# Attention weights of a four-layer graph network: one maximum and minimum read from PSUM, with the keys' factor multiplied into the values

## What was changed

The weight is divided by E1: it becomes min(max(R, ratio), limit) with ratio = E2/E1, in one VectorE operation that reads R from the PSUM bank. E1 is multiplied into the values, and into the column that gives the denominators (`factors`, `values`, `values3`). Nodes without neighbours are found by a product of `limit` with a tiny column (`lone`, `keep`), and the mean of the values is added for them by a product of one row. R's parts are taken as the upper halves of its own words, in two steps. In the third layer the weights become the stationary side. The bias parts move from VectorE to ScalarE and GpSimd. The lists of steps are written anew, in the third layer's end too, and some products of zeros are put at the start and before four steps of TensorE.

```diff
-FILLERS = """"""
+FILLERS = """
+    0:fold_qk=3 0:rows0=2 0:fold_qk3=3 3:attend3=3"""
+HEAD_FILLERS = 9
...
# TensorE
     def attend(g, u):
...
                             mm = pe.matmul(out_bank[:, k:k + GV], Wt[p][:, m, h, n * P:(n + 1) * P], G[p][:, m, h, :],
-                                           start=m == 0, stop=m == NB - 1)
+                                           start=m == 0, stop=m == NB - 1 and h > 0)
+                        if h == 0:
+                            pe.wait_ge(sig.lone_ready, g + 1)
+                            mm = pe.matmul(out_bank[:, 0:GV], alone[0:1, g, n * P:(n + 1) * P], mean_row[0][0:1, p, :],
+                                           start=False, stop=True)
+                def lone(g):
+                    for m in range(NB):
+                        pe.matmul(out_bank[0:1, 0:N], tiny[:, :], limit[g][:, m, :], start=m == 0, stop=m == NB - 1)
+                    for n in range(NB):
+                        for m in range(NB):
+                            pe.matmul(out_bank[:, N + P + n:N + P + n + 1], limit[g][:, m, n * P:(n + 1) * P], tiny[:, :],
+                                      start=m == 0, stop=m == NB - 1)
...
+                    pe.matmul(out_bank[0:1, N:N + P], node_sum[0][:, g:g + 1], Wsum[:, :],
+                              start=True, stop=True).then_inc(sig.lone_done, 1)
                 def attend3(g):
...
-                        for m in range(NB):
-                            for k in range(PAIR):
-                                mm = pe.matmul(out_bank[k * HALF:(k + 1) * HALF, c * N:(c + 1) * N],
-                                               V3[g % 2][:, m, PAIR * c + k, :], Wt3[g % 2][:, m, PAIR * c + k, :],
-                                               start=m == 0, stop=m == NB - 1)
-                def turn_out3(g):
...
+                        for n in range(NB):
+                            for h in range(PAIR * c, PAIR * (c + 1)):
+                                k = (n * H3 + h) * GV3
+                                for m in range(NB):
+                                    pe.matmul(out_bank[:, k:k + GV3], Wt3[p][:, m, h, n * P:(n + 1) * P], V3[p][:, m, h, :],
+                                              start=m == 0, stop=False)
+                                mm = pe.matmul(out_bank[:, k:k + GV3], alone[0:1, g, n * P:(n + 1) * P],
+                                               mean_row[3][0:1, p, h * GV3:(h + 1) * GV3], start=False, stop=True)
# ScalarE
                 def values(g, c):
...
-                    copy_out(count("tensor", "values", g, c), sig.val_done, G[g % 2][:, m, 4 * half:4 * half + 4, 0:P],
-                             bank(g, "values", c)[:, :].rearrange("p (h e) -> p h e", e=P), sig.val_ready)
+                    for k in range(4):
+                        h = 4 * half + k
+                        last = nc.scalar.activation(G[p][:, m, h, 0:P], bank(g, "values", c)[:, k * P:(k + 1) * P],
+                                                    ACT.Copy, scale=G[p][:, m, h, P:GV])
                 def exponentials(g, s):
...
-                    nc.scalar.activation(R_parts[s][p][:, :], logs[0:QROWS, :], ACT.Exp, scale=1.0 - slope[s])
-                    nc.scalar.activation(row_RE[s][p][keys, 1, :], logs[keys, :], ACT.Exp,
-                                         scale=slope[s]).then_inc(sig.E2_done[s], 1)
-                    act.wait_ge(sig.E2_done[s], g + 1)
-                    nc.scalar.activation(logs, logs, ACT.Exp, scale=exponent[s][:, 0:1]).then_inc(sig.row_E_ready[s], 1)
+                    nc.scalar.activation(row_R[s][p][:, :], logs[s][p][0:QROWS, :], ACT.Exp,
+                                         scale=1.0 - slope[s]).then_inc(sig.row_R_ready[s], 1)
-                def edges(g, s, c):
...
-                            last = nc.scalar.activation(weight_buffer[s][p][:, m, h, :],
-                                                        bank(g, f"spread{s}", c)[:, k * N:(k + 1) * N], ACT.Relu,
-                                                        scale=E[s][p][:, m, 0, h:h + 1], bias=nE[s][p][:, m, h:h + 1])
+                def factors(g, s):
...
+                    column = G[p][:, :, :, P] if s == 0 else V3[p][:, :, :, D3]
+                    nc.scalar.activation(ratio[s][p][:, :, :], near[s][p][:, :, :], ACT.Exp, scale=-slope[s])
+                    nc.scalar.activation(column, far[s][p][:, :, :], ACT.Exp, scale=slope[s]).then_inc(sig.factors_ready[s], 1)
# VectorE
-                def bias_parts(g):
...
+                def distances(g, s):
...
+                    nc.vector.tensor_scalar(near[s][p][:, :, :], turned, -NEAR[s], (1 - slope[s]) / slope[s], ALU.max,
+                                            ALU.mult).then_inc(sig.near_done[s], 1)
+                    dve.wait_ge(sig.near_done[s], g + 1)
+                    nc.vector.scalar_tensor_tensor(out=far[s][p][:, :, :], in0=turned, scalar=-FAR[s],
+                                                   in1=near[s][p][:, :, :], op0=ALU.max,
+                                                   op1=ALU.add).then_inc(sig.far_done[s], 1)
                 def weights(g, s, c):
...
-                    dve.wait_ge(sig.edge_done[s], count("scalar", f"edges{s}", g, c))
-                            last = nc.vector.scalar_tensor_tensor(out=w, in0=w, scalar=E[s][p][:, m, 1, h:h + 1],
-                                                                  in1=limit[g][:, m, :], op0=ALU.add, op1=ALU.min)
+                    dve.wait_ge(sig.spread_done[s], count("tensor", f"spread{s}", g, c))
+                    dve.wait_ge(sig.factors_ready[s], g + 1)
...
+                            last = nc.vector.scalar_tensor_tensor(
+                                out=weight_buffer[s][p][:, m, h, :], in0=bank(g, f"spread{s}", c)[:, k * N:(k + 1) * N],
+                                scalar=ratio[s][p][:, m, h:h + 1], in1=limit[g][:, m, :], op0=ALU.max, op1=ALU.min)
+                def values3(g):
...
+                    nc.vector.tensor_tensor(V3[p][:, :, :, 0:D3].rearrange("p m h e -> p (m h) e"),
+                                            bank(g, "values3")[:, 0:N].rearrange("p (k e) -> p k e", e=D3),
+                                            column.broadcast_to([P, NB * H3, D3]), ALU.mult).then_inc(sig.V3_ready, 1)
                 def head_sum(g, group):
...
+                    nc.vector.tensor_tensor(others, others,
+                                            keep_rows[:, g, :].unsqueeze(2).broadcast_to([P, NB, hi - max(lo, 1)]),
+                                            ALU.mult).then_inc(sig.rden_kept, 1)
# GpSimd
                 def split(g, s):
...
-                    nc.gpsimd.tensor_tensor(rest1[s][:, :], R, parts[:, :], ALU.subtract).then_inc(sig.rest1_done[s], 1)
-                    nc.gpsimd.tensor_tensor(part2[s][:, :], R, parts[:, :], ALU.subtract).then_inc(sig.part2_done[s], 1)
...
-                    nc.gpsimd.tensor_tensor(parts[second, :], R[second, :], parts[second, :],
-                                            ALU.subtract).then_inc(sig.second_ready[s], 1)
-                    nc.gpsimd.tensor_tensor(parts[third, :], rest1[s][third, :], part2[s][third, :],
-                                            ALU.subtract).then_inc(sig.parts_ready[s], 1)
+                    nc.gpsimd.tensor_tensor(two_parts, two_parts, upper_half(two_parts),
+                                            ALU.subtract).then_inc(sig.rest_done[s], 1)
+                    pool.wait_ge(sig.rest_done[s], g + 1)
+                    nc.gpsimd.tensor_tensor(low, low, upper_half(low), ALU.subtract).then_inc(sig.parts_ready[s], 1)
```

More of the change, by code:

```diff
@@ L100 @@
-    gpsimd="""
[L101 to L105, removed]
+        0:fold_qk 0:rows0 0:fold_qk3 0:fold_values/0 0:fold_values/1 1:rows0 0:turn_K0 0:values/2 0:values/3
@@ new lines @@
+    gpsimd="""
+        0:limits 0:split0 0:sum_weights 3:limits 1:split0 2:split0 0:own_terms 0:x_terms 0:bias_rest 3:split0
+        1:own_terms 0:residual0 1:x_terms 0:rsqrt/T 2:x_terms 0:bias1 1:residual0 1:rsqrt/T 3:x_terms 0:rsqrt/C
+        1:rsqrt/C 0:rms 2:rsqrt/T 2:own_terms 3:own_terms 2:bias1 0:bias2 1:bias2 3:residual0 3:rsqrt/T 2:rsqrt/C 1:rms
+        3:bias1 0:rsqrt/D 2:rms 3:rsqrt/C 1:rsqrt/D 3:rms 0:split3 3:bias2 2:rsqrt/D 1:split3 3:rsqrt/D 2:split3
+        0:rsqrt/F 1:residual3 3:split3 1:rsqrt/F 2:rsqrt/F 3:rsqrt/F""",
@@ L208, in bank_read @@
             s = int(name[-1])
-            return [(self.edge_done[s], count("scalar", f"edges{s}", g, *args))]
+            return [(self.weight_ready[s], count("vector", f"weights{s}", g, *args))]
         if name == "hidden2":
@@ L307, in gnn_stack @@
         heads, slope = {0: H0, 3: H3}, {0: A0, 3: A3}
[L309 to L312 removed]
+        logs = {s: two(f"logs{s}", [KROW + heads[s], N]) for s in (0, 3)}
+        row_R = {s: two(f"row_R{s}", [QROWS, N]) for s in (0, 3)}
         kmax = {s: two(f"kmax{s}", [KROW + heads[s], 1]) for s in (0, 3)}
```

(115 more changed lines are left out.)

315 lines of the change are left out of this document (152 added, 163 removed).

## The program it belongs to

```python
def layer0(x, adj):                     # 8 heads of 128, slope 0.01
    v = heads(x @ fc_w + fc_b)
    e = leaky_relu(v @ q_w + q_b + T(v @ k_w + k_b) + (1 - adj) * -1e9, 0.01)
    return sigmoid(merge(softmax(e) @ v) @ fp_w + fp_b + x)
def layer1(x, adj):
    return relu(((1 + eps) * x + adj @ x) @ W1 + b1) @ W2 + b2
def layer2(x, adj):
    h = rmsnorm((eps * x + adj @ x) @ W1 + b1) * w
    return silu(h) @ W2 + b2
def layer3(x, adj):                     # 4 heads of 32, slope 0.2
    h = heads(x @ W)
    e = where(adj > 0, leaky_relu(h @ a1 + T(h @ a2), 0.2), -9e15)
    return merge(softmax(e) @ h)
for layer in (layer0, layer1, layer2, layer3):
    x = layernorm(x + layer(x, adj))
```

## The kernel as it stood

| what | value |
|---|---|
| device time, median of 3 runs | 145.21 us (143.98 to 145.47) |
| profiled execution, its own time | 142.96 us |
| span of its slowest core | 141.2 us |
| busy PE / weight loads / DVE / ACT / POOL | 115.0 / 90.4 / 126.4 / 95.7 / 66.8 us |
| DVE: the bias of the third layer split into parts (`bias_parts`), sum of its rows | 6.0 us |
| granted TensorE clock, core of the page | 0.971 of full speed |

### One profiled run, no edit

How to read it: one execution, slowest core, us unless ns; L and a number is a source line. 1 busy time by engine, 2 the same in 40 slices (tenths; PEclk the granted TensorE clock), 3 DMA queues, 4 the chain that set the end, 5 groups by cost and what they waited for, 6 DMA issues and landing times. The chain is left out here.

```text
span 141.2 us, 2656 instructions; the slowest of 8 cores (139.6 to 141.2 us)
## 1 busy us (share of the span) xinstructions
PE 115.0 (81%) x756; PEld 90.4 (64%) x760; DVE 126.4 (89%) x424; ACT 95.7 (68%) x228; POOL 66.8 (47%) x109
## 2 busy tenths in 40 slices
PE   0879998369999999999999999989976687756700
PEld 0859454069859975999889978669665544633300
DVE  5449999999998999899999998799799998999992
ACT  4002899995299979999424574849789779999100
POOL 1004498906800396686059348716523926132351
PEclk9999999986999999999999999999999999999985
DMA  4799850000000000000000000000000000000022
GB/s 137 179 306 245 289 186 18 0 5 0 2 0 0 5 0 5 0 5 0 0 0 0 5 0 2 2 0 5 0 0 0 0 0 0 7 0 0 14 60 74
DMA packets 4573, 5.47 MB, mean 39 GB/s; under 512 B 336, under 2 KB 3920, under 8 KB 4560
## 3 DMA queue, kind: packets, MB, share of 16 engines
q1 hardware_dynamic: 4560, 5.32, 13.4%
HBM read 4.79 MB, written 0.52 MB: 38 GB/s over the span
## 5 line engine op out<-in xcount | busy, mean ns | idle before, releaser
L677 ACT ACTIVATE Wt<-bank,nE,E 128x256 f32<-128x256 f32 x96 | 46.0, 588 | 5.4 <-PE bank L471 5.2
L934 DVE SCALAR_TENSOR_TENSOR Wt<-Wt,E,limit 128x256 f32<-128x256 f32 x96 | 42.3, 508 | 0.7 <-ACT Wt L677 0.7
L504 PE MATMUL bank<-G,Wt 128*128 128x129 f32 x256 | 33.0, 283 | 3.6 <-issue 3.6
L504 PEld LDWEIGHTS bank<-G,Wt 128*128 128x128 f32 x256 | 31.8, 199 | 6.3 <-issue 5.4
L490 PE MATMUL bank<-Wp,xT 128*128 128x512 f32 x32 | 15.6, 604 | 0.3 <-ACT Wp L620 0.3
L956 DVE SCALAR_TENSOR_TENSOR zsum<-bank,rden,zsum 128x128 f32<-128x128 f32 x56 | 15.5, 344 | 0.3
L1135 POOL TENSOR_TENSOR rest<-row_RE,R_parts 72x256 f32<-72x256 f32 x6 | 8.0, 1336 | 10.5 <-ACT row_RE L652 10.5
L1078 POOL TENSOR_TENSOR own<-adjT,own_share 128x256 f32<-128x256 f32 x8 | 6.2, 795 | 12.4 <-DMA adjT<-adjT 10.3
L471 PE MATMUL bank<-R_parts,select 72*128 72x256 bf16 x48 | 8.6, 279 | 2.2 <-POOL R_parts L1143 2.2
L1101 POOL TENSOR_TENSOR x_twice<-zsum,x_twice 128x256 f32<-128x256 f32 x3 | 2.3, 771 | 15.8 <-ACT zsum L695 8.1
L714 ACT ACTIVATE tanh<-bank 128x512 f32<-128x512 f32 x8 | 4.8, 598 | 6.1 <-PE bank L544 3.5
(11 more groups left out here) (139 smaller groups left out, 251.4 us busy)
## 6 DMA issues: line engine op xcount, KB each, us to landing
adjT<-adjT SPq DMA_DIRECT2D x4, 256.0 KB, 10.0
late_sb<-late SPq DMA_DIRECT2D x1, 833.0 KB, 12.5
rows_sb<-row_pack SPq DMA_DIRECT2D x1, 704.0 KB, 10.7
xT<-xT SPq DMA_DIRECT2D x4, 128.0 KB, 8.0
fpw_sb<-fpw SPq DMA_DIRECT2D x1, 512.0 KB, 7.8
x_in<-x SPq DMA_DIRECT2D x4, 128.0 KB, 11.6
out<-x SPq DMA_DIRECT2D x4, 128.0 KB, 1.8
fold_sb<-fold SPq DMA_DIRECT2D x1, 320.0 KB, 4.5
```

Source lines behind the costliest of these rows:

```text
L504: mm = pe.matmul(out_bank[:, k:k + GV], Wt[p][:, m, h, n * P:(n + 1) * P], G[p][:, m, h, :], start=m == 0, stop=m == NB - 1)
L677: last = nc.scalar.activation(weight_buffer[s][p][:, m, h, :], bank(g, f"spread{s}", c)[:, k * N:(k + 1) * N], ACT.Relu, scale=E[s][p][:, ...
L934: last = nc.vector.scalar_tensor_tensor(out=w, in0=w, scalar=E[s][p][:, m, 1, h:h + 1], in1=limit[g][:, m, :], op0=ALU.add, op1=ALU.min)
```

## Expected

The prediction took VectorE to set the end: 145.2 us less some 6 for VectorE and 2 for the shorter chain into the first weights, near 137. It forecast 137.5 us, range 130.5 to 143.5, with 0.77 for faster.

## Timing with the edit

The edit cost 26.6% of the run time.

The changed kernel takes 182.37 us (median of 5 runs, 180.12 to 182.47), the kernel before 144.1 us on the same chip (143.26 to 145.47). The ratio is 1.2665, with a 95% interval of 1.2584 to 1.2745: 38.3 us slower.

A forecast was written before the change was run, and what follows sets the result against it.

The forecast's parts named there:

- the copy and the turning of the products go, which is about cancelled by the added one-row products: Third layer: dropping the copy and turning of the products is about offset by added one-row products; no figure given.
- What counts is VectorE: The end of the run hangs on VectorE, which net loses some 6 us; ScalarE does not set the end.
- the weight operation from PSUM costs nothing extra: VectorE's 96 weight operations, 508 ns each, should cost nothing extra reading PSUM; half of the difference, 4 us, put as saved.
- where 2 were forecast: Chain into the first weights: two exponentials go and four split steps become two, shortening it by about 2 us.
- The rival named in the prediction: TensorE, full from 40 to 80 us, gets neighbour counts and one-row products, waits for PSUM banks: 148 us; slower had 0.13.

## Afterwards

### Why the prediction was wrong

The prediction was 137.5 us, faster; the kernel takes 182.4 us and is 38.3 us slower.

**Main cause.** The third layer's products on TensorE. They became 32 groups that take longer at any clock (29 us at the high one, where 8.0 of products and 2.5 of turning stood before), and the clock falls in them (50 us at the low one). Most of it hangs on the one-row products that add the mean of the values for nodes without neighbours: with those 32 products left out of the third layer the changed kernel takes 159.9 us, 22.5 of the 38.3 us less, and 32 times the 0.71 us that one of them costs at the low clock is 22.7. These 22.5 us belong to the one-row products and the low clock together: with the one-row products kept and the values stationary again, the cores that kept their clock ended at 156.8 to 160.8 us, but in every execution some core lost it, so that the kernel took 178.7 us at best. The rest came out by runs as follows: with the values stationary as before and no one-row products in the third layer it takes 157.0 us (3 us less), and without TensorE's neighbour work in the first layer as well 153.8 us (3 us less). Some 10 us are then left, and they are there although the product is the old one. TensorE's clock falls to 0.50 at 118 us there too, behind waits; by the spans of cores that lost it for a longer and a shorter time it is worth some 7 us in the kernel of 157.0 us, against the kernel before (the span fell by 3.7 us from a core with some 34 us at the low level to one with some 21, and the kernel before has some 8). That share is an estimate, not isolated by a run, and what the last 3 us are is open.

**The step that failed: "the copy and the turning of the products go, which is about cancelled by the added one-row products".** It gave no figure for either side. What went was 2.5 us of turning on TensorE and 2.5 us of copies on ScalarE. Two entries of a one-row product add 0.46 us to a group of 0.44 us at the high clock and 0.71 us to one of 0.85 at the low one, so 32 of them cost 15 to 23 us. The new orientation was no term of the sum either: its full products alone are 14 us at the high clock and 27 at the low one, where they were 8.0. One row is not a small product: its load of the stationary side took 182 ns where a full one took 190 (113 to 115.6 us). The Trainium skill says as much in "TensorE: Matmul & The Clock Gate", section "LDWEIGHTS (loading the stationary operand)": the load's time goes by the number of columns, not by the number of rows; the trace agrees. The load is not the whole price, though: at the high clock a one-row entry lengthens the series by 0.23 us and a full one by 0.11, and why is not shown.

**The clock was no term of the sum at all.** Before, it stood at 1.00 through the third layer on the core of the page. On two others, 0 and 7, it was at 0.73 and 0.70 from 120 to 124 us, and they ended no later for it (140.9 and 140.7 us, against 141.2): VectorE, busy for 3.87 of these 4 us, set the pace. After, it falls at 116 us in the core of the page and a group takes 1.56 us in place of 0.90; over 32 groups that is some 21 us, which is contained in the shares above. What it is worth was seen on one program: with the values stationary and the one-row products between, a core that kept its clock ended at 158.8 us, and a core that lost it in the same execution at 176.9. The Trainium skill's page "TensorE: Matmul & The Clock Gate", section "What's actually happening", gives the two levels as 1.2 and 2.4 GHz, and the rows show these two, 0.50 and 1.00. Its section "HAM oscillation — how this bites in real kernels" tells of a clock lost behind idle gaps. The rows bear that out in part only. In the changed kernel with the third layer's product put back and its one-row products left out the clock did fall behind waits (0.77, 1.34 and 1.03 us, then 0.50), but the kernel before had waits of 1.02, 1.53 and 1.38 us and kept 1.00 on the core of its page. In the changed kernel TensorE was busy for 4.00 of 4.00 us from 112 to 116 and from 116 to 120, and the clock fell from 0.97 to 0.50. There the measurement decides. 48 products of zeros put between the groups did not hold it.

**"What counts is VectorE" failed with it.** The sum for VectorE was right, 6 us less forecast and 6.2 measured (126.4 to 120.2), though in part by luck: groups that it left out moved as well, the product with the gate's tanh from 5.3 to 6.8 us, the normalisations and the bias terms some 2 us down. As forecast, the weight operation from PSUM costs nothing extra (476 ns against 508); the first layer's product begins 3 us earlier, where 2 were forecast. But VectorE set the end only as long as TensorE kept up. TensorE was the other engine without room, 19.87 and 19.95 of 20 us from 40 to 60 and from 60 to 80 us, and its added work was priced at nothing. The first layer's products, begun 3 us earlier, end 4 us later: with TensorE's neighbour counts, summed weights and one-row products left out there (7.9 us of TensorE) the last of them starts 3.1 us earlier, and 3.1 us show in the time.

**The rival named in the prediction** (TensorE gets the neighbour work and waits for banks, 148 us) had the right engine and the wrong place and size. At the start of the third layer's products the two kernels are abreast (113.0 and 114.3 us); the loss comes behind it, 68 us to the end in place of 27.

**Open.** What in the series of 33-column products lets the clock fall, and whether another order of the last layers' steps would close TensorE's gaps with the old product: putting the old order back gave 160.2 us for the kernel with the old product and no one-row products in the third layer (157.0 in the new order), with new gaps of 2.87 and 3.24 us. The new order of the first layers and the products of zeros at the start and before four steps (8.8 us of TensorE) stayed in every run made from the changed kernel, so what they cost or give isn't known. The effects don't simply add, either: the new orientation alone in the kernel before costs 13 us, and within the change, without one-row products, 3. The likely reason is that the clock is low there already; no run shows it.

### What to carry to other kernels

When two engines have no room, price what a change adds to the second as carefully as what it takes from the first; here 6 us off VectorE were right in size and did not show in the time. A product of one row is not a small one: here each of its entries lengthened the series by twice what a full one did, so take the price of such products from rows of their own shape before they go into a series. And write down what the clock will be in each stretch: a last stage that depends on TensorE's high clock can lose 18 us on the same program when the clock falls, while it cost nothing on cores where VectorE was busy all the while.

### What the runs showed of the hardware

- TensorE's clock fell to its low level while the engine had no gap (busy 4.00 of 4.00 us, twice), in a series of products of 33 columns with a load of 128 columns each and one-row products between, on all eight cores. With products of 256 columns and loads of 64, and one-row products between, seven of eight cores kept it high in one execution and one lost it; over four executions 22 of 32 did.
- Two products that alternate on the two halves of the output's partitions overlap: 64 entries of 387 ns took 8.0 us in the kernel before. Head after head, and with the one-row products between, they took 17.2 us at the high clock; which of the two differences did it was not separated.
- A one-row product between full ones costs about as much as the two full ones before it: a group of four full entries takes 0.44 us, and with two one-row entries behind it 0.90.
